# Softmax attention: the value product in two column blocks, and the row sums turned in mid-step

**Profile.** The page is one execution under the profiler, slowest core; times in us unless marked ns, Lnnn a source line. Parts: engine busy times, 40 slices in busy tenths (PEclk is TensorE's granted clock), DMA queues, the critical chain, the costliest instruction groups (busy, mean ns, idle before and its releaser), DMA issues. The chain is left out here.

```text
span 663.0 us, 9513 instructions; the slowest of 8 cores (659.4 to 663.0 us)
## 1 busy us (share of the span) xinstructions
PE 542.3 (82%) x3294; PEld 248.9 (38%) x3310; DVE 443.0 (67%) x934; ACT 369.4 (56%) x564; POOL 195.5 (29%) x207
## 2 busy tenths in 40 slices
PE   0588879778989999999986589889697859899956
PEld 0334445532422222222232335455354535343334
DVE  3479997756669889999831468998676534362234
ACT  0656543336568888888876144533274505377724
POOL 1107775240014532131233000781055540000004
PEclk9699999887979999999999789999899959889979
DMA  8480000000000000000000000000000000000000
GB/s 231 135 261 1 1 0 1 0 25 11 9 1 10 1 2 1 3 0 1 2 1 0 1 1 1 0 1 1 0 1 1 1 1 0 0 17 1 1 1 16
DMA packets 8275, 12.36 MB, mean 19 GB/s; under 512 B 3700, under 2 KB 6324, under 8 KB 7972
## 3 DMA queue, kind: packets, MB, share of 16 engines
q1 hardware_dynamic: 7700, 11.24, 5.6%
q10 hardware_dynamic: 528, 0.52, 0.3%
HBM read 11.43 MB, written 0.26 MB: 18 GB/s over the span
## 5 line engine op out<-in xcount | busy, mean ns | idle before, releaser
L1499 ACT ACTIVATE pt<-banks 128x1024 f32<-128x1024 f32 x128 | 124.2, 1028 | 7.4 <-PE banks L1376 7.4
L1528 DVE TENSOR_REDUCE maxima<-banks 128x1 f32<-128x512 f32 x156 | 100.0, 682 | 12.5 <-PE banks L1363 12.2
L613 PE MATMUL banks<-x_high,w 128*128 128x512 f16 x208 | 81.9, 394 | 5.3 <-DVE moe_s L698 3.5
L613 PE MATMUL banks<-x_low,w 128*128 128x512 f16 x208 | 81.7, 393 | 0.0
L1389 PE MATMUL banks<-pt,v_aug 128*32 128x512 f32 x512 | 69.7, 616 | 9.4 <-POOL pt L1636 7.3
L1363 PE MATMUL banks<-k_stack,q_stack 48*128 48x512 f16 x206 | 67.2, 398 | 5.7 <-DVE o L1558 1.4
L635 PE MATMUL banks<-w,moe_h_halves 128*128 128x256 bf16 x416 | 55.4, 277 | 16.1 <-DVE moe_h_halves L703 13.1
L1376 PE MATMUL banks<-q_stack,k_stack 58*128 58x512 f16 x256 | 65.6, 392 | 0.7 <-ACT pt L1499 0.6
L680 ACT ACTIVATE moe_s<-banks 128x512 f32<-128x512 f32 x52 | 30.7, 595 | 49.7 <-PE banks L613 49.6
L1636 POOL TENSOR_TENSOR pt<-pt,mask_factor 128x512 f32<-128x512 f32 x32 | 40.5, 1265 | 49.0 <-ACT pt L1499 49.0
L635 PEld LDWEIGHTS banks<-w,moe_h_halves 128*128 128x128 f16 x416 | 39.1, 99 | 36.4 <-DVE moe_h_halves L703 22.0
(11 more groups left out here) (324 smaller groups left out, 960.0 us busy)
## 6 DMA issues: line engine op xcount, KB each, us to landing
w<-in_w SPq DMA_DIRECT2D x3, 832.0 KB, 9.8
w_gate_up<-in_w_gate_up SPq DMA_DIRECT2D x1, 2048.0 KB, 11.1
q_stack<-max_rows SPq DMA_DIRECT2D x128, 0.5 KB
w_proj<-in_w_proj SPq DMA_DIRECT2D x1, 1024.0 KB, 14.2
x<-in_x SPq DMA_DIRECT2D x1, 512.0 KB, 7.5
x<-in_x ACTq DMA_DIRECT2D x1, 512.0 KB, 8.7
wqk<-in_wqk SPq DMA_DIRECT2D x1, 512.0 KB, 10.6
copies<-in_copies SPq DMA_DIRECT2D x1, 512.0 KB, 5.9
```

What stands on the lines that cost most here:

```text
L613: mm = pe.matmul(PS[:, bank, :], w[:, d, cols], src[:, d, n * CH:(n + 1) * CH], start=(d == 0 and q == 0), stop=(d == 1 and q == 1))
L1499: act.activation(PT[:, r % 2, heads, :], PS[:, heads, :], ACT.Exp).then_inc(exp_done, 1)
L1528: dve.tensor_reduce(M[:, p, cols_at(TPC * e + j, 1), half], PS[:, RING["max", a][0], :], X_AX, ALU.max).then_inc(max_done, 1)
```

**Old kernel.**

| | us |
|---|---|
| three runs | 677.85, 675.84, 665.39 (median 675.84) |
| the profiled execution | 664.98, span of its slowest core 663.0 |
| exponentials of the attention steps | first at 190.9, last at 359.6 |
| TensorE busy | 542.3 (82% of the span) |
| VectorE busy | 443.0 (67%) |
| ScalarE busy | 369.4 (56%) |
| GpSimd busy | 195.5 (29%) |

**Reference program.**

```python
qg = q.reshape(B, T, KV, G, D)
scores = jnp.einsum('btkgd,bskd->bkgts', qg, k) * scale
mask = jnp.tril(jnp.ones((T, T), dtype=scores.dtype))
scores = scores + mask[None, None, None]
p = jax.nn.softmax(scores, axis=-1)
out = jnp.einsum('bkgts,bskd->btkgd', p, v).reshape(B, T, C)
return out @ wo.T + bo
```

**Change tried.** The value product of a step is issued in two blocks of 256 columns, one behind each pair of score slots of the next step. The first block carries the waits (for the exponentials, the mask factor, the sums' bank), the second one signals that the product is done. Transposing and normalizing a row's sums moves from the end of a step to the middle, between its two pairs, and the order of the ring follows.

```diff
--- before.py
+++ after.py
@@ -1195,14 +1195,20 @@
         beside.add("pool", s + 7, self.apply)
 
 
+def slots_of_pair(r, pair):
+    first = AHEAD + GRP * r + 2 * pair
+    return range(first, first + 2)
+
+
 def ring_places():
 
 
     order = [("max", a) for a in range(AHEAD)]
     for r in range(STEPS):
-        order += [("max", a) for a in range(AHEAD + GRP * r, AHEAD + GRP * (r + 1)) if a < NSLOTS]
-        if r % ST == 3 and r >= ST:
-            order.append(("turned_out", r // ST - 1))
+        for pair in range(2):
+            order += [("max", a) for a in slots_of_pair(r, pair) if a < NSLOTS]
+            if r % ST == 3 and r >= ST and pair == 0:
+                order.append(("turned_out", r // ST - 1))
     order.append(("turned_out", QSTEPS - 1))
     end = order.index(("max", NSLOTS - 1))
     held, out = {}, {}
@@ -1376,19 +1382,22 @@
                     pe.matmul(PS[:, g, :], KS[rows, unit, st * P:(st + 1) * P], QS[rows, p, :],
                               start=True, stop=True).then_inc(score_ready, 1)
 
-                def pv(r):
+                def pv(r, part):
                     ev, st = r // ST, r % ST
-                    pe.wait_ge(exp_done, 2 * r + 2)
-                    if own[r]:
-                        pe.wait_ge(masked, sum(own[:r + 1]))
-                    if r == 0:
-                        pe.wait_ge(v_stored, NKV)
-                    if st == 0 and ev:
-                        pe.wait_ge(os_ready, ev)
+                    queries = cols_at(part * CH // 2, CH // 2)
+                    if part == 0:
+                        pe.wait_ge(exp_done, 2 * r + 2)
+                        if own[r]:
+                            pe.wait_ge(masked, sum(own[:r + 1]))
+                        if r == 0:
+                            pe.wait_ge(v_stored, NKV)
+                        if st == 0 and ev:
+                            pe.wait_ge(os_ready, ev)
                     for g in range(GRP):
-                        mm = pe.matmul(PO[32 * g:32 * g + 32, :], VA[:, ev % NKV, st, :], PT[:, r % 2, g, :],
-                                       start=(st == 0), stop=True, skip_group_check=True)
-                    mm.then_inc(pv_done, 1)
+                        mm = pe.matmul(PO[32 * g:32 * g + 32, queries], VA[:, ev % NKV, st, :], PT[:, r % 2, g, queries],
+                                       start=(st == 0 and part == 0), stop=True, skip_group_check=True)
+                    if part:
+                        mm.then_inc(pv_done, 1)
 
                 def turn_o(ev):
                     bank = take("turned_out", ev)
@@ -1428,15 +1437,16 @@
                         score(r, 2 * pair)
                         if a + 1 < NSLOTS:
                             maxima(a + 1)
-                    if r:
-                        pv(r - 1)
-                    if st == 3 and ev:
-                        turn_o(ev - 1)
+                        if r:
+                            pv(r - 1, pair)
+                        if st == 3 and ev and pair == 0:
+                            turn_o(ev - 1)
                     if AHEAD + GRP * r >= NSLOTS:
                         pe.wait_ge(max_done, REDUCED[NSLOTS - 1])
                         pe.wait_ge(norm_done, QSTEPS - 2)
                     beside.run("pe", r, pe)
-                pv(STEPS - 1)
+                for part in range(2):
+                    pv(STEPS - 1, part)
                 turn_o(QSTEPS - 1)
 
             @block.scalar
@@ -1595,8 +1605,8 @@
                             maxima(a)
                         if a <= NSLOTS + TURN_LAG:
                             combine(a)
-                    if st == 3 and ev:
-                        normalize(ev - 1)
+                        if st == 3 and ev and a % GRP == 1:
+                            normalize(ev - 1)
                     if AHEAD + GRP * r >= NSLOTS:
                         dve.wait_ge(biased, 1)
                     beside.run("dve", r, dve)
```

**Predicted.** TensorE, VectorE and ScalarE were taken to run close together in the 64 attention steps, at 2.66 us each. 665 us, plus 27, minus 3, is 689; an allowance for longer runs gives 691 us, range 678 to 704.

**Effect.** Change in run time: +5.0%.

The changed kernel takes 696.62 us (median of four runs, 696.46 to 705.93) against 670.99 us for the kernel before in the same comparison; the ratio is 1.0498 with a 95% interval from 1.0351 to 1.0645. The change made the kernel slower. The profiled execution after is the one of 705.93 us. Its cores 4 and 5 spent some 10 us more than the others behind the attention steps, at a lower granted clock (0.84 and 0.85 from 390 to 700 us, against 0.90 on core 6), so spans are compared on core 6: 663.0 us before, 694.2 us after.

A forecast was written before the change was run, and what follows sets the result against it.

The forecast's parts named there:

- the direction: Whole kernel: the change makes it slower by over 2%, chance 0.78; forecast 691 us.
- The loop: Masked steps: one step's last exponential through mask, half the value product and scores to the next step's exponential, 3.55 us.
- The reference: Attention stage before the change: a step takes 2.66 us, against which the 3.55 us are set.
- the term of 27 us for the 32 masked steps: Masked attention steps: each loses 0.85 to 0.9 us to the mask's wait, some 27 us, little of it caught up.
- The gain in steps without a mask: The 32 unmasked steps: halving the value product smooths TensorE's order, perhaps 0.1 us saved in each, 3 us.
- the sum: Whole kernel: 665 us for the profiled execution, plus 27, minus 3, is 689 us.
- The rival of the prediction: Attention steps: mask's wait overlaps TensorE's ring-bank stalls, halves remove ScalarE's 0.2 us idle per step; about 658 us; no chance of its own.

**Why the direction was right and the size too small.**

**The main cause.** In the 32 masked steps, the first half of the product of probabilities and values waits for GpSimd's mask, and it now stands ahead of the second pair's scores. TensorE takes its matmuls in order, so scores and exponential wait with it. With the same matmuls at the same places, and only the masked half issued second with the wait behind the scores, the stage from the first mask to the last took 162.26 us in place of 197.15, and the kernel's ratio to before fell from 1.0498 to 0.9805. With the wait left ahead of the scores in half of the masked steps it was 181.05 us.

The Trainium skill says the same of the queue ("TensorE: Matmul & The Clock Gate", "Step-by-step: what each phase is for"): matmuls keep program order, and only weight loads are pulled ahead. The trace agrees: scores whose inputs were ready started 0.57 us behind the halted block, after 1.42 us of idle time on TensorE.

**The loop was named rightly.** The prediction drew it from one exponential through the mask, half a product, the scores and back to the next exponential. The trace shows just this chain, with VectorE, ScalarE and TensorE each idle for 1.0 to 1.4 us of a turn.

**Its length was too short; this step failed.** The loop was put at 3.55 us against 2.66 for a step before, 0.85 to 0.9 us lost each. Measured, the mean distance between the masks of neighbouring masked steps went from 2.62 to 3.84 us, 1.22 lost each. The reference was sound; the loop was not. A plain one is 3.72: half the product 0.57 instead of 0.5, the scores until the exponential 0.64 instead of 0.59, and one exponential 1.02 to 1.03 instead of 0.97, half of a back-to-back pair. The pair's overlap is lost when each waits for its own scores. The rest of the mean comes from the few longer distances: 4.31 where the transposes of the sums stand in the loop too, three times 0.59 more; 4.55 and 4.59 in the first group, where the granted clock was 0.50 from 190 to 200 us (the lower of TensorE's two levels) and 0.83 from 200 to 210; and 4.20 in the last group, where it was 0.66 from 383 to 388 us. So the term of 27 us for the 32 masked steps was too small: putting the wait behind the scores took 34.9 us off the stage.

**The gain in steps without a mask was put too low as well, which offset part of the first error.** Forecast were 3 us. With the wait behind the scores, the stage is 5.5 us shorter than before (162.26 against 167.73), and the seven distances between groups of masked steps, which hold all unmasked steps, went from 104.85 to 99.64 in sum. In the changed kernel this gain is hidden: those distances stayed at 104.89, because each also holds one masked wait; with just these and one more wait per group put behind the scores, they were 98.97. What moving the transposes and the normalization to mid-step does to this gain was not measured alone. Together: 34.9 us lost by the wait, less 5.5 gained, are 29.4 us on the stage, where the sum had 27 less 3.

**The time and the change were forecast from different levels.** The forecast of 691 us was the 665 us of the profiled execution before, plus 24 (27 lost, 3 gained), plus 2 for longer runs; the median then known was 675.84. Against that, 691 is a rise of 2.2%; against 665, the level of the shorter runs of before (665.39 and 666.13), it is 3.9%. Measured were 4.98%, and 31.2 us on the span of core 6 where the sum had 24. That 696.62 us lay within the forecast range of 678 to 704 doesn't make the change right: it was forecast too small from either level.

**The rival of the prediction,** about 658 us, let the mask's wait overlap with other stalls of TensorE, while the halves of the product take away 0.2 us in each step for which ScalarE idles for scores. The first doesn't hold: the wait adds to the loop. The time is close to that of another kernel, 660.33 us with the wait behind the scores, but not for the reason given. ScalarE's wait for scores in front of the exponentials was 7.4 us in 24 places before, not 0.2 us in each of 64 steps, and in that kernel it was 14.8. What fell there, between 190 and 353 us on core 6, are ScalarE's waits for TensorE in front of the rectified differences for the row maxima (18.1 to 2.7 us) and VectorE's in front of its reductions of the maxima (12.2 to 3.3).

**The split is not the cost.** Both blocks one behind the other at the old place, behind the second pair's scores, gave a ratio of 0.9946 (0.9896 to 0.9996), with mask distances as before (2.33, 2.97 and 2.12 us in a group against 2.32, 2.97 and 2.12).

**What to carry to other kernels.**

Where an in-order engine waits, ask what stands behind the wait in its queue. Moving work earlier moves its waits earlier too, and a wait that was harmless at the end of a step can close a loop through three engines when it comes ahead of what feeds them. Before splitting a block, see which part each wait belongs to: a half that doesn't touch the masked columns needn't wait for the mask, and issued first, with the wait behind the scores, it turned a ratio to before of 1.0498 into 0.9805. And take a loop's parts from instructions that stand alone in the trace, not as halves of overlapped pairs.

**What the runs showed of the hardware that was not expected.**

- Two halves of the value product in a row take 1.00 us until the next scores, as one whole does (0.99); apart, with scores between them, each takes 0.57 (245.57 to 246.14), so 1.14 in all. The 0.14 us belong to the separation, not to the number of instructions.
- Two exponentials in a row mostly take 1.94 to 1.95 us, single ones 1.02 to 1.06 each.
- The kernel with the whole product between the pairs, whose TensorE stood idle longest in front of it (60.6 us on its slowest core, 43.9 in the changed kernel, 9.4 before), also ran with a lower granted clock: 0.85 on average from 190 to 420 us on core 6, against 0.97 from 190 to 360 us for the kernel before. In a window with a clock of 0.66 its masked distance was 5.45 us, at 1.00 it was 4.15. Whether the idle time brought the lower clock isn't shown: this rests on one execution, and in the changed kernel the granted clock of the stage fell only from 0.97 to 0.96.
